# Three shared PSUM banks for maxima and per-chunk work, and a first attention in 64-row products with its maxima spread one step at a time

## The diff under test

- Keys and queries of the first attention are stored as in the second: `KH` and `KL` (high part and remainder of the keys, each half of the image in its 64 partitions), `QA` and `QB` (the same of the queries, in both halves), and `KS` with `QS` for the shift. A score tile is now four products of 64 rows (high x high, remainder x high, high x remainder, shift) and the two tiles of a pair use the two row halves: 8 products of 64 rows in place of 4 of 128.
- Maxima of both attentions, query projections, row of maxima, denominators, reciprocals and output projections share three banks (4, 5 and 7) in fixed turn, worked out by `ring_order` and `ring_places`. `claim` waits, ahead of each use, for the last use of that bank.
- The first attention takes `steps_at` too: two maxima products per step, eight steps ahead, four in each of the first eight steps of chunk 0. Its scores are issued two steps ahead, and a step's order is maxima, scores, values.
- Its other work gets fixed steps in the middle of the chunk. ACT copies the denominators to SBUF first (`keep_denominators`), and DVE's reciprocals read them there.
- In the second attention this other work isn't divided any more, and each product writes 64 partitions: denominators 8 products in place of 4, output projection 2 side by side, `scale` two halves.
- GpSimd adds 592 columns and DVE 432 (760 and 264 before); the last chunk's division stays.
- `project` computes one key product per round in place of two, on block weights; `first_pass` uses both row halves.

```diff
-GCOLS = 760
+GCOLS = 592
-RECIPROCAL_AT, KEEP_AT, SCALE_AT, BIAS_AT, FINISH_AT = 10, 14, 18, 19, 20
-DENOMINATOR_AT, SPREAD_AT, OUT_AT, PROJECT_AT, ROW_AT = (3, 5, 7, 9), (11, 13), (15, 17), (21, 23), (31, 33)
-ROUND_AT, REMAINDER_AT, SHIFT_AT = 23, 24, 34
+FOLD_AT, DENOMINATOR_AT, KEEP_AT, RECIPROCAL_AT, OUT_AT, FINISH_AT = 4, (7, 4), (9, 7), ((10, 12), 4), (13, 9), 16
+SPREAD_AT, BIAS_AT = 6, 12
+QUERIES_AT, ROUND_AT, ROW_AT, SHIFT_AT = 18, 19, (31, 30), (33, 31)
+RING = (4, 5, 7)
...
+            def claim(*key):
+                before = ring[key][1]
+                if before is not None:
+                    pe.wait_ge(*freed(before))
+                return bank_of(*key)
...
+            def maxima(cg, p):
+                for to, v in steps_at(cg, p):
+                    if v == 0:
+                        pe.wait_ge(q_ready, to + 1)
+                    kc, qt = divmod(v, QT)
+                    for e in range(HV):
+                        bank = claim("max", to, v, e)
+                        pe.matmul(bank, QA[side(e), to % QBUF, qt * P:(qt + 1) * P], KH[side(e), at(kc * QC, QC)], start=True,
+                                  stop=True).then_inc(max_ready[ring["max", to, v, e][0]], 1)
...
                 def scores(cg, p):
                     pe.wait_ge(probs_ready, cg * PAIRS + p + 1)
-                    for keys, queries in ((KA, QA), (KB, QB)):
+                    tile = at(p * KT, KT)
+                    products = ((KH[:, tile], QA[:, cg % QBUF, :]), (KL[:, tile], QA[:, cg % QBUF, :]),
+                                (KH[:, tile], QB[:, cg % QBUF, :]), (KS, QS[:, cg % HV, :]))
+                    for n, (keys, queries) in enumerate(products):
                         for t in range(2):
-                            mm = pe.matmul(ps[:, 2 * (p % 2) + t, :], keys[:, at((2 * p + t) * KT, KT)],
-                                           queries[:, cg % HV, :], start=keys is KA, stop=keys is KB)
+                            mm = pe.matmul(ps[:, 2 * (p % 2) + t, :], keys[side(t), :], queries[side(t), :],
+                                           start=n == 0, stop=n == 3)
...
+                    for p in range(PAIRS):
+                        if p == QUERIES_AT and cg < LCH - 2:
+                            project_queries(0, cg + 2)
+                        maxima(cg, p)
+                        if p + 2 < PAIRS:
+                            scores(cg, p + 2)
+                        elif not last:
+                            if p + 2 == PAIRS:
+                                pe.wait_ge(shift_ready, cg + 2)
+                            scores(cg + 1, p + 2 - PAIRS)
                         values(cg, p)
+                        if not first:
+                            if p == DENOMINATOR_AT[0]:
+                                denominators(cg - 1)
+                            if p == OUT_AT[0]:
+                                project_out(cg - 1)
+                        if p == ROW_AT[0] and not last:
+                            max_row(cg + 1)
```

More of the change, by code:

```diff
@@ L43 @@
 QT = QC // P
[L44 to L45 removed]
+MXC = KCH * QT // HV
 QPARTS = 4
@@ L123, in gpsimd_columns, with ring_places @@
+def ring_places():
+    places, newest, maxima, turn = {}, [None] * len(RING), [0] * len(RING), 0
+    for key in ring_order():
+        at_end = key[0] in ("den", "spread", "out") and key[1] % LCH == LCH - 1
+        b = len(RING) - 1 if at_end else turn % len(RING)
+        turn += 1
+        if key[0] == "max":
+            maxima[b] += 1
+        places[key] = b, newest[b], maxima[b]
+        newest[b] = key
+    return places
 def gpsimd_columns(cg):
@@ L200, in column, with stacked @@
         return block(where)[:, names.index(name)]
[L202 to L205 removed]
+    def stacked(copies, halves=range(HV)):
+        return [C * h + 1 + KD * i + d for h in halves for i in copies for d in range(KD)]
     for b in range(HV):
@@ L532, in finish @@
             def finish(att, c, b, cg, added_up=0):
-                half = slice(C * b, C * b + C)
+                rows = side(b)
                 if att == 0:
@@ L948, in first_pass, with max_row @@
+            def max_row(cg):
+                pe.wait_ge(max_final, cg + 1)
+                bank = claim("row", cg)
+                for qt in range(QT):
+                    for i in range(HV):
+                        mm = pe.matmul(bank[side(i), qt * P:(qt + 1) * P], mx16[:, qt:qt + 1].broadcast_to([P, C]), ident16[:, :],
+                                       start=True, stop=True)
+                mm.then_inc(mrow_ready, 1)
             def first_pass(att):
-                rows = slice(0, C if att else P)
@@ new lines, in spread_reciprocals @@
+                def spread_reciprocals(cg):
+                    pe.wait_ge(rcol_ready, cg - LCH + 1)
+                    bank = claim("spread", cg)
+                    for qt in range(QT // 2):
+                        for i in range(HV):
+                            part = i * QT // 2 + qt
+                            mm = pe.matmul(bank[side(i), qt * P:(qt + 1) * P], rcol[:, part:part + 1].broadcast_to([P, C]), ident,
+                                           start=True, stop=True)
+                    mm.then_inc(rden_ps, 1)
@@ new lines, in chunk @@
+                def chunk(cg, first, last):
+                    for p in range(PAIRS):
+                        maxima(cg, p)
+                        if p > 0:
+                            add_sums(cg, p - 1)
+                        elif not first:
+                            add_sums(cg - 1, PAIRS - 1)
+                        if not first:
+                            if p == FOLD_AT:
+                                fold_sums(cg - 1)
+                            if p in RECIPROCAL_AT[0]:
+                                reciprocals(cg - 1, RECIPROCAL_AT[0].index(p))
+                            if p == OUT_AT[0]:
+                                scale(0, cg - 1)
+                        if p == QUERIES_AT and cg < LCH - 2:
+                            query_remainders(cg + 2)
```

570 lines of the change are left out of this document (229 added, 341 removed).

## The program it belongs to

```python
# layer 0, c = 64, n = 9216; layer 2 has the same form with 8 channels in f and g and 32 in h
theta_x = conv1x1(x, theta_w, theta_b).reshape(b, c, n).transpose(0, 2, 1)
phi_x = conv1x1(x, phi_w, phi_b).reshape(b, c, n)
g_x = conv1x1(x, g_w, g_b).reshape(b, c, n).transpose(0, 2, 1)
attn = jax.nn.softmax(jnp.einsum('bnc,bcm->bnm', theta_x, phi_x), axis=-1)
y = jnp.einsum('bnm,bmc->bnc', attn, g_x)
return batch_norm(conv1x1(y, w_w, w_b)) + x
```

## Where the time went without the edit

| | before |
|---|---|
| device time, runs shown | 3079.64 and 3128.99 us, median 3104.32 |
| profiled execution, device time | 3081.11 us |
| its span, slowest core | 3079.3 us (all cores 3076.0 to 3079.3) |
| PE busy | 2948.8 us, 96% |
| DVE busy | 2573.8 us, 84% |
| ACT busy | 1537.3 us, 50% |
| POOL busy | 1288.6 us, 42% |
| exponentials, L672 | 1318.4 us, 1296 of 1023 ns |
| reductions for maxima, L1587 and L1489 | 787.2 and 783.5 us, 1224 each |
| sums on DVE, L1472 | 684.9 us, 612 |
| values, L1111 and L988 | 700.4 and 698.2 us, 2592 passes each |

### Profiler output for the unedited kernel

The page is one execution under the profiler, slowest core; times in us unless marked ns, Lnnn a source line. Parts: engine busy times, 40 slices in busy tenths (PEclk is TensorE's granted clock), DMA queues, the critical chain, the costliest instruction groups (busy, mean ns, idle before and its releaser), DMA issues. The chain is left out here.

```text
span 3079.3 us, 37200 instructions; the slowest of 8 cores (3076.0 to 3079.3 us)
## 1 busy us (share of the span) xinstructions
PE 2948.8 (96%) x13447; PEld 852.1 (28%) x13447; DVE 2573.8 (84%) x3765; ACT 1537.3 (50%) x1676; POOL 1288.6 (42%) x782
## 2 busy tenths in 40 slices
PE   6999999999999999999997888999999999999998
PEld 2222222222222222222223431222222222222224
DVE  7999999999999999999977967777777777777743
ACT  4444444444444444444453334666666666666664
POOL 1677777777777777777775720000000000000000
PEclk9999999999999999999998987999999999999997
DMA  1000000000000000000000000000000000000000
GB/s 53 1 1 1 1 1 1 1 1 1 1 1 1 1 1 1 1 1 1 1 1 1 1 1 1 1 1 1 1 1 1 1 1 1 1 1 1 1 1 8
DMA packets 1512, 7.04 MB, mean 2 GB/s; under 512 B 304, under 2 KB 688, under 8 KB 1200
## 3 DMA queue, kind: packets, MB, share of 16 engines
q1 hardware_dynamic: 1040, 3.00, 0.3%
q10 hardware_dynamic: 288, 1.67, 0.2%
HBM read 4.03 MB, written 0.59 MB: 1 GB/s over the span
## 5 line engine op out<-in xcount | busy, mean ns | idle before, releaser
L672 ACT ACTIVATE probs<-ps 128x1024 f32<-128x1024 f32 x1296 | 1318.4, 1023 | 1170.3 <-PE ps L977 813.1
L1587 DVE TENSOR_REDUCE mxp_all<-ps 128x1 f32<-128x512 f32 x1224 | 787.2, 686 | 285.3 <-PE ps L1092 283.7
L1489 DVE TENSOR_REDUCE mxp_all<-ps 128x1 f32<-128x512 f32 x1224 | 783.5, 678 | 25.7 <-PE ps L968 23.3
L1472 DVE TENSOR_TENSOR acc<-acc,probs 128x264 f32<-128x264 f32 (+1 forms) x612 | 684.9, 1119 | 26.5 <-ACT probs L672 23.8
L1111 PE MATMUL ps<-probs,arena 128*64 128x512 f32 x2592 | 700.4, 619 | 1.0 <-ACT osb L653 0.5
L988 PE MATMUL ps<-probs,arena 128*64 128x512 f32 x2592 | 698.2, 617 | 0.0
L522 POOL TENSOR_TENSOR acc_odd<-acc_odd,probs 128x760 f32<-128x760 f32 (+1 forms) x288 | 514.7, 1787 | 180.2 <-ACT probs L672 180.1
L522 POOL TENSOR_TENSOR acc<-acc,probs 128x760 f32<-128x760 f32 (+1 forms) x288 | 512.9, 1781 | 165.9 <-ACT probs L672 165.5
L544 POOL TENSOR_TENSOR X<-X,tmp 64x512 f32<-64x512 f32 x34 | 43.6, 1283 | 1195.5 <-ACT tmp L734 1194.1
L977 PE MATMUL ps<-QA,arena 128*128 128x512 f16 x1296 | 393.1, 385 | 0.0
L977 PE MATMUL ps<-QB,arena 128*128 128x512 f16 x1296 | 386.4, 380 | 0.0
(11 more groups left out here) (187 smaller groups left out, 1471.5 us busy)
## 6 DMA issues: line engine op xcount, KB each, us to landing
X<-image SPq DMA_DIRECT2D x3, 768.0 KB, 14.5
par<-params ACTq DMA_DIRECT2D x1, 1264.5 KB, 14.7
out_dram<-arena SPq DMA_DIRECT2D x4, 144.0 KB, 2.0
par<-params ACTq DMA_DIRECT2D x1, 363.0 KB, 8.6
arena<-X SPq DMA_DIRECT2D x2, 24.0 KB, 2.4
```

Of the source, the lines that this page charges most:

```text
L672: act.activation(probs[:, n % SLOTS, :], S[n % 2], ACT.Exp).then_inc(probs_ready, 1)
L1472: dve.tensor_tensor(acc[:, cg % 2, cols_here], so_far, probs[:, n % SLOTS, cols_here], ALU.add).then_inc(acc_v, 2 if p == 1 else 1)
L1489: dve.tensor_reduce(mxp[:, qt, at(kc, 1)], MB[qt % 2], AX.X, ALU.max).then_inc(max_taken[qt % 2], 1)
L1587: dve.tensor_reduce(mxp_all[:, cg % 2, qt, at(kc, 1)], MB[qt % 2], AX.X, ALU.max).then_inc(max_taken[qt % 2], 1)
```

## Timing with the edit

The changed kernel takes 2885.81 us (median of 11 runs), the kernel before 3105.81 (median of 10).

What follows compares the result with a forecast made beforehand. It took PE as full, with a second-attention wait for DVE to free a bank. From 3081.1 us, changes in chunks, key projections and second first pass sum to −173.5: 2907.6, forecast 2908, range 2850 to 3006.

Steps and rivals of the forecast that it cites:

- the likeliest case: Whole kernel: the forecast of 2908 us itself, own range 2855 to 2965, chance 0.70.
- Steady step, first attention: First attention, plain step: 2.20 us instead of 2.30, with two shapes and two turns on PE.
- Inserted work: First attention, per chunk: denominators, output projection, query projection and row of maxima add 2.1 us on PE.
- Waits: First attention, per chunk: 0.8 us for the queries' bank, 0.6 for `scale`, 0.4 for final maxima, 1.8 in the chunk.
- The final maxima: First attention, mid-chunk: a 128x4 operation that may meet GpSimd's add, 0 to 0.6 us, taken 0.4.
- 0.5 of slack per step: First attention, steady step: DVE ends 0.5 us before its next reductions can start, cover for its extra work.
- rival A: First attention: DVE falls one add behind GpSimd, 2.52 us a step; 3006 if half the steps, 3104 if all; chance 0.14.
- B: Both attentions: slow releases of the three shared banks block scores and values too, 2973 us; chance 0.09.
- C: First attention: pairs of 64-row score products don't run side by side, +570, about 3480 us; chance 0.04.
- D: Both attentions: denser products draw the clock down; a quarter of the time at 1.2 GHz gives about 3550 us; chance 0.03.
- Second attention: Second attention: steps of 1.55 us, inserts 3.0 and waits 1.4 make a chunk 60.2, which is −4.7.
- Double steps: First eight steps of chunks 0 and 18, with four maxima products each: 3.35 and 2.7 us per step.

Runs made afterwards that it cites:

- experiment 4: Changed kernel with the first attention's score products over all 128 rows instead of 64 (scores wrong): 3478.86 us, one run.
- experiment 8: Kernel before the change with GpSimd adding 592 columns instead of 760: 3078.80 us profiled, ratio 1.001.
- experiment 6: Changed kernel with GpSimd adding 760 columns instead of 592: 2922 to 2925 us, ratio to the kernel before 0.949.
- experiment 7: Changed kernel with 760 columns on GpSimd and the final maxima taken right behind the chunk's last reductions, ahead of the add: 2882.33 and 2885.63 us.
- experiment 5: Changed kernel with queries projected behind the maxima (2856.63 us), its ring cut from three banks to two: 3021.30 us, one run.
- experiment 9: Changed kernel with each key projection product issued twice into the same bank: 2895.99 us, +13.9, one run.
- experiment 3: Changed kernel with queries projected behind the maxima, and first-attention denominators and output projection ahead of the values: 2838.65 to 2839.65 us.

## Review

### Why the prediction was right, and where it was off

The forecast of 2908 is 26 us above the profiled execution and 22 above the median, inside the likeliest case's own range. The main mechanisms held; most gains were put too small, and some terms that miss cancel.

- **Steady step, first attention: 2.20, measured 2.19 to 2.20.** Pairs 0.22 apart, one turn less; experiment 4 gives the turn as 0.11 where 0.10 was taken, and experiments 4 and 8 show that 2.30 was PE's.
- **Inserted work: 2.1, measured 2.04.** Denominators and output 0.43 each, queries 0.95, row 0.23.
- **Waits: 1.8, measured 1.74, but made up otherwise.** The queries' bank was taken at 0.8 and cost 0.58 or 0.76; `scale` was taken at 0.6 and cost 1.07, near its upper bound; the final maxima were taken at 0.4 and cost nothing. The chunk came to 82.77 for 83.2. That the waits' sum fits is luck: `scale` was 0.47 too cheap, the other two were 0.53 too dear together.
- **The final maxima were the thin place.** The step named the right hazard (a 128x4 operation that may meet GpSimd's add) but bounded it at 0.6. Experiments 6 and 7 show 1.6 at the instruction and 2.5 per chunk, as DVE then stays behind for five steps. The "0.5 of slack per step" was real (0.39 idle), but it was costed for the edit's pace only, not as what keeps rival A away. The column split was held to be cover, without a price: it is worth 41 us here with the final maxima where they stand, nothing once they are moved (experiment 7), and nothing in the kernel before.
- **Rival A did occur**, in two steps per chunk behind `scale`; inserts on PE then let DVE back, as the forecast argued. The other rivals did not: no wait of several microseconds at the ring (B), pairs side by side (C), clock 1.00 (D). In the kernel before, the line of the clock has three slices below 9 in the middle and one at the end, not one in all; from 43 to 1560 us and from 1925 to 2925 us it was 1.00 too.
- **Second attention: −4.7 per chunk, measured −5.5.** The step that failed in size is the denominators: 0.9, built as four pairs at 0.22, as if a one-column product cost a stream of 512. They took 0.41 (a step of 1.96), about 0.10 per pair. Queries took 0.86 for 0.96, and already the two halves of 0.64 in the earlier trace rows, less four turns of 0.10, give 0.88; the row of maxima took 0.22 for 0.25. The waits of 1.4 hold (output copy 0.32, scale 0.17, queries' bank 0.83 to 1.0). The forecast named the third bank for the even step, and experiment 5 confirms that; how much of the 5.5 hangs on it alone stays an estimate, 3.3.
- **Double steps: 3.35 and 2.7, measured 3.36 and 2.72.** The release of the banks sets them, as forecast; the terms as written add up to 3.3 and 2.6. Chunk 0's rest was 1.1 shorter.
- **Key projections: −8.5 each, by experiment 9 −7.7.** The first exponential nevertheless came 10.8 earlier. Its start varied from 69.6 to 72.3 us among kernels whose start is the same, and the kernel before with 592 columns starts it at 80.2 and not 82.1, so the remaining 3 us lie near that spread.
- **Second first pass: −7.7, measured −7.4.** A half unit takes 1.73 and no longer 2.14; there are 18.
- **Reciprocals from SBUF: hidden.** Their row lies right beside a POOL add, neither longer than alone:

```profile
771.74 0.95 DVE L1476 RECIPROCAL rden<-rden 128x128 f32<-128x128 f32 x1
...
771.99 1.44 POOL L539 TENSOR_TENSOR acc<-acc,probs 128x592 f32<-128x592 f32 x1 [0.75 <-ACT probs L688]
```

The upper bound of 2 per chunk was not needed. The trace agrees with the rule cited from the Trainium skill (SBUF — State Buffer, Who interferes with whom). The same section names `tensor_scalar` among the operations that can contend with GpSimd for the shared pair of ports. Whichever issues first then holds the pair for its whole instruction, and the other waits. The 1.75 us of experiment 6 agrees, and that was the sentence to apply to L1442.

### What to carry to other kernels

Where several short-lived results share a ring of banks, price each use by the time from its claim to the next claim of the same bank, and put slow uses (two engines in a row to release them) behind the fast ones of their step: it was worth 25 us here. Work that another engine waits for goes ahead of long work of its own step. And where two engines exclude each other, slack is worth more than its length: where it is too short, one meeting of a tiny instruction costs a run of steps, so look at how near each small instruction lies to the other engine's start.

### What the runs showed of the hardware

- A `tensor_scalar` of 128x4 elements from SBUF to SBUF took 0.17 us alone and 1.75 when it started 0.07 behind a GpSimd add of 1.79; a reciprocal of 128x128 from SBUF beside such an add stayed at 0.95.
- Two 64-row products on the two halves of the array stream in 0.22 together, also four pairs in a row that accumulate in two banks; eight of them took 0.87, and eight over 128 rows 1.83 with a turn of 0.10 in it.
- The turn between a 128-row and a 64-row shape costs 0.10 to 0.11 of PE (0.32 against 0.21 for the same two products).
- fp32 products of one column with 128 rows cost about 0.10 per pair, against 0.22 for a stream of 512 columns in 16 bits.
- PE busy in 1299 to 1300 of 1300 us on every one of the eight cores (experiment 3) kept a granted clock of 1.00.
